# A graph layer on 512 nodes: node 4p+k in partition p instead of nodes spread over four 32-partition bands

**Trace summary.** How to read it: one execution, slowest core, us unless ns; L and a number is a source line. 1 busy time by engine, 2 the same in 40 slices (tenths; PEclk the granted TensorE clock), 3 DMA queues, 4 the chain that set the end, 5 groups by cost and what they waited for, 6 DMA issues and landing times.

```text
span 246.8 us, 4859 instructions
## 1 busy us (share of the span) xinstructions
PE 214.6 (87%) x934; PEld 160.8 (65%) x934; DVE 207.2 (84%) x428; ACT 165.8 (67%) x463; POOL 181.0 (73%) x192
## 2 busy tenths in 40 slices
PE   0398099799999999999999999999999999999930
PEld 0154068468686878787787778787878687877820
DVE  0226268899999999999999999999999999999761
ACT  2227262978869696859694969687885969593601
POOL 3001388797969899969898898989996989796110
PEclk9999869999999999999999999999999999999995
DMA  6999999998999998999999998999899999701011
GB/s 136 191 214 200 195 206 193 201 166 190 186 223 187 213 207 180 195 223 198 169 216 201 222 192 197 201 217 206 184 186 229 189 202 195 130 0 43 3 44 42
DMA packets 63015, 43.01 MB, mean 174 GB/s; under 512 B 4192, under 2 KB 54752, under 8 KB 63008
## 3 DMA queue, kind: packets, MB, share of 16 engines
q1 hardware_dynamic: 62880, 42.68, 93.5%
q0 software_dynamic: 128, 0.26, 0.5%
HBM read 38.73 MB, written 4.19 MB: 174 GB/s over the span
## 4 chain that ended last, share of the span: by engine, by line
PE 38%; SPq 20%; DMA 12%; issue 11%; DVE 8%; ACT 7%; POOLq 0%; DVEq 0%; ACTq 0%
SPq L202 17%; DMA xs<-in_x_dram 8%; PE rel_ps L657 6%; DMA blocks<-in_adj_dram 5%; PE rel_ps L658 4%; PE rel_ps L659 4%; PE y_ps L657 3%; DVE best L422 3%; PE y_ps L659 3%; PE y_ps L658 3%; PE z_ps L658 3%; PE z_ps L659 3%; PE z_ps L657 3%; PE rel_ps L741 2%; ACT a_hi L257 2%
## 5 line engine op out<-in xcount | busy, mean ns | idle before, releaser
L550 POOL TENSOR_TENSOR a_lo<-a,a_hi 128x512 fp32r<-128x512 f32 x60 | 76.3, 1293 | 1.6 <-ACT a_hi L257 1.6
L375 DVE STREAM_TRANSPOSE at<-blocks 128x512 f32<-128x512 f32 x64 | 44.0, 692 | 14.3 <-DMA blocks<-in_adj_dram 14.3
L267 ACT ACTIVATE at_hi<-at 128x512 fp32r<-128x512 f32 x64 | 40.9, 640 | 2.9 <-DVE at L375 2.9
L257 ACT ACTIVATE a_hi<-a 128x512 fp32r<-128x512 f32 x64 | 39.5, 617 | 4.8 <-DMA a<-in_adj_dram 4.8
L557 POOL TENSOR_TENSOR at_lo<-at,at_hi 128x512 fp32r<-128x512 f32 x30 | 38.2, 1295 | 1.4 <-ACT at_hi L267 1.4
L564 POOL TENSOR_TENSOR x_lo<-xs,x_hi 128x512 fp32r<-128x512 f32 x15 | 21.2, 1415 | 21.3 <-ACT x_hi L277 21.3
L277 ACT ACTIVATE x_hi<-xs 128x512 fp32r<-128x512 f32 x15 | 9.5, 632 | 39.8 <-DMA xs<-in_x_dram 39.8
L425 DVE TENSOR_TENSOR best<-rel_ps,best 128x512 f32<-128x512 f32 x48 | 32.9, 685 | 2.8 <-PE rel_ps L741 1.6
L285 ACT ACTIVATE o<-t,shift,rstd 128x128 f32<-128x128 f32 x62 | 25.7, 483 | 12.9 <-DVE shift L468 12.6
L594 POOL TENSOR_TENSOR rstd<-var_eps,neg_half 128x4 f32<-128x4 f32 x16 | 16.3, 1021 | 14.1 <-DVE var_eps L462 14.1
L657 PE MATMUL y_ps<-at_hi,x_hi 128*128 128x512 f32 x60 | 26.3, 438 | 0.0
(11 more groups left out here) (74 smaller groups left out, 510.2 us busy)
## 6 DMA issues: line engine op xcount, KB each, us to landing
a<-in_adj_dram SPq DMA_DIRECT2D x64, 256.0 KB, 4.8
blocks<-in_adj_dram SPq DMA_DIRECT2D x64, 256.0 KB, 8.3
xs<-in_x_dram SPq DMA_DIRECT2D x64, 64.0 KB, 6.1
out_dram<-o SPq DMA_DIRECT2D x64, 64.0 KB, 2.7
w<-in_w_dram SPq DMA_DIRECT2D x1, 448.0 KB, 10.8
bias<-in_b_dram SPq DMA_DIRECT2D x4, 64.0 KB, 5.8
tables<-in_tables_dram POOLq DMA_DIRECT2D x1, 194.5 KB, 4.0
w_edge<-in_w_dram POOLq DMA_DIRECT2D x1, 56.0 KB, 5.4
```

Of the source, the lines that this page charges most:

```text
L257: act.activation(a_hi[odd][:, j, :], a[odd][:, j, :], ACT.Copy, accum_out=sums[odd][:, j:j + 1]).then_inc(a_hi_done, 1)
L267: act.activation(at_hi[odd][:, k, :], at[odd][:, k, :], ACT.Copy, accum_out=sums[odd][:, C + k:C + k + 1]).then_inc(at_hi_done, 1)
L375: dve.transpose(at[odd][:, k, :], blocks[odd][:, :, k * Q:(k + 1) * Q]).then_inc(at_tr, 1)
L550: pool.tensor_tensor(a_lo[odd][:, j, :], a[odd][:, j, :], a_hi[odd][:, j, :].bitcast(F32), ALU.subtract).then_inc(a_lo_done, 1)
```

**Timings so far.**

- time, median of 3 runs: 248.46 us (247.34 to 248.65)
- span of the profiled execution: 246.8 us
- TensorE matmul busy (PE): 214.6 us, 87%
- VectorE busy (DVE): 207.2 us, 84%
- ScalarE busy (ACT): 165.8 us, 67%
- GpSimd busy (POOL): 181.0 us, 73%
- loads and stores by the main queue: 42.68 MB in 62880 packets, 93.5% of 16 engines' span

**Reference program.**

```python
def _L0_gnn_ref(features, A1, A2, W, W_edges, b):
    eye = jnp.zeros_like(A1) + jnp.eye(N, dtype=A1.dtype)
    shifted = jnp.roll(eye, 1, axis=0)
    A_fwd = [A1, A2, shifted]
    A_list = A_fwd + [jnp.swapaxes(a, 1, 2) for a in A_fwd]
    A_list.append(eye)
    A = jnp.stack(A_list, axis=0)
    HW = jnp.einsum('bnf,rfo->rbno', features, W[:, :F]) + jnp.einsum('rd,rdo->ro', W_edges, W[:, F:])[:, None, None, :]
    AHW = jnp.einsum('rbnm,rbmo->rbno', A, HW)
    return jnp.max(AHW, axis=0) + b

x = _layernorm(x + _L0_gnn_ref(x, adj, adj, L0_gnn_W, L0_gnn_W_edges, L0_gnn_b), axis=-1)
```

**Modification.** Node 4p+k now lies in partition p, chunk k, so four nodes that follow each other in memory lie in one partition. Adjacency, x, bias and output move in one whole-width transfer each (the adjacency's `blocks` still in four). Since a chunk is now every fourth node, the column reorderings become accesses with a step of four elements: the stream transpose reads `blocks` with that step, the split of the transposed x writes (and VectorE reads) with it, and the last maximum writes elements 128 apart in groups of four. The transposed x in PSUM is now written contiguously.

```diff
-    x_d = x.rearrange("g (q k c) f -> g q c k f", q=4, c=Q)
-    adj_d = adj.rearrange("g (q k c) m -> g q c k m", q=4, c=Q)
-    out_d = out.rearrange("g (q k c) f -> g q c k f", q=4, c=Q)
-    bias_d = b.rearrange("(q k c) o -> q c k o", q=4, c=Q)
+    x_d = x.rearrange("g (p k) f -> g p k f", k=C)
+    adj_d = adj.rearrange("g (p k) m -> g p k m", k=C)
+    out_d = out.rearrange("g (p k) f -> g p k f", k=C)
+    bias_d = b.rearrange("(p k) o -> p k o", k=C)
...
+        def by_chunk(tile):
+            return tile[:].rearrange("p (n k) -> p k n", k=C)
+
+        def chunks_of(tile):
+            return tile[:].rearrange("p (k n) -> p k n", k=C)
...
-                four(a[odd], adj_d[graph], a_in[odd])
+                sp.dma_start(a[odd][:], adj_d[graph]).then_inc(a_in[odd], 16)
                 after(sp, at_tr, C * (graph - 1))
                 four(blocks[odd], blocks_d[graph], blocks_in[odd])
...
-                four(xs[odd], x_d[graph], x_in[odd])
+                sp.dma_start(xs[odd][:], x_d[graph]).then_inc(x_in[odd], 16)
...
-                for q in range(4):
-                    sp.dma_start(out_d[graph][q], o[odd][q * Q:(q + 1) * Q]).then_inc(stored[odd], 16)
+                sp.dma_start(out_d[graph], o[odd][:]).then_inc(stored[odd], 16)
...
-                act.activation(xt_hi[odd][:], xt_ps[:], ACT.Copy).then_inc(xt_hi_done, 1)
+                act.activation(by_chunk(xt_hi[odd]), chunks_of(xt_ps), ACT.Copy).then_inc(xt_hi_done, 1)
...
-                    act.activation(sum_rows[:].rearrange("p (q k c) -> p k q c", q=4, k=C)[:, k],
-                                   misc_ps[:, 0:P].rearrange("p (q c) -> p q c", q=4), ACT.Copy,
+                    act.activation(by_chunk(sum_rows)[:, k], misc_ps[:, 0:P], ACT.Copy,
                                    scale=chunk_mask[:, k:k + 1]).then_inc(sum_rows_done, 1)
...
-                dve.transpose(at[odd][:, k, :], blocks[odd][:, :, k * Q:(k + 1) * Q]).then_inc(at_tr, 1)
+                dve.transpose(at[odd][:, k, :], blocks[odd][:].rearrange("p i (c k) -> p k i c", k=C)[:, k]
+                              ).then_inc(at_tr, 1)
...
-                dve.tensor_tensor(xt_lo[odd][:], xt_ps[:], xt_hi[odd][:].bitcast(F32),
+                dve.tensor_tensor(by_chunk(xt_lo[odd]), chunks_of(xt_ps), by_chunk(xt_hi[odd]).bitcast(F32),
                                   ALU.subtract).then_inc(xt_lo_done, 1)
...
-                    nodes = "p (q k c) -> p q k c"
-                    op = dve.tensor_tensor(best_by_chunk[:].rearrange("p (k q c) -> p q k c", k=C, q=4),
-                                           ps.rearrange(nodes, q=4, k=C), best[:].rearrange(nodes, q=4, k=C),
-                                           ALU.max)
+                    op = dve.tensor_tensor(best_by_chunk[:].rearrange("p (k n) -> p n k", k=C),
+                                           ps.rearrange("p (n k) -> p n k", k=C),
+                                           best[:].rearrange("p (n k) -> p n k", k=C), ALU.max)
...
-                    op = pe.transpose(xt_ps[:].rearrange("p (q k c) -> p k q c", q=4, k=C)[:, k], xs[odd][:, k, :],
-                                      ident)
+                    op = pe.transpose(xt_ps[:, k * P:(k + 1) * P], xs[odd][:, k, :], ident)
```

More of the change, by code:

```diff
@@ L216, in load @@
                 after(sp, y_mm, graph - 1)
-                four(xs[odd], x_d[graph], x_in[odd])
+                sp.dma_start(xs[odd][:], x_d[graph]).then_inc(x_in[odd], 16)
             def store(odd, graph):
                 after(sp, o_done, C * (graph + 1))
-                for q in range(4):
-                    sp.dma_start(out_d[graph][q], o[odd][q * Q:(q + 1) * Q]).then_inc(stored[odd], 16)
-            four(xs[0], x_d[0], x_in[0])
-            four(a[0], adj_d[0], a_in[0])
+                sp.dma_start(out_d[graph], o[odd][:]).then_inc(stored[odd], 16)
+            sp.dma_start(xs[0][:], x_d[0]).then_inc(x_in[0], 16)
+            sp.dma_start(a[0][:], adj_d[0]).then_inc(a_in[0], 16)
             four(blocks[0], blocks_d[0], blocks_in[0])
@@ L228, in _ @@
             load(1, 1)
-            four(bias, bias_d, bias_in)
+            sp.dma_start(bias[:], bias_d).then_inc(bias_in, 16)
             load(0, 2, after_first=True)
@@ L243, in _ @@
                     sp.wait_ge(done, before + n + 1)
-                    sp.dma_start(out_d[GRAPHS - 1][:, :, j], o[1][:, j, :]).then_inc(stored[1], 16)
-            for s in stored:
-                sp.wait_ge(s, 64 * (GRAPHS // 2))
+                    sp.dma_start(out_d[GRAPHS - 1][:, j], o[1][:, j, :]).then_inc(stored[1], 16)
+            sp.wait_ge(stored[0], 16 * (GRAPHS // 2))
+            sp.wait_ge(stored[1], 16 * (GRAPHS // 2 - 1 + C))
         @block.scalar
@@ L253, in split_a @@
                 if j == 0:
-                    act.wait_ge(a_in[odd], 64 * (half + 1))
+                    act.wait_ge(a_in[odd], 16 * (half + 1))
                     after(act, z_mm, g - 1)
@@ L271, in split_xt @@
                 act.wait_ge(xt_tr, 2 * half + odd + 1)
-                act.activation(xt_hi[odd][:], xt_ps[:], ACT.Copy).then_inc(xt_hi_done, 1)
+                act.activation(by_chunk(xt_hi[odd]), chunks_of(xt_ps), ACT.Copy).then_inc(xt_hi_done, 1)
             def round_x(half, odd):
-                act.wait_ge(x_in[odd], 64 * (half + 1))
+                act.wait_ge(x_in[odd], 16 * (half + 1))
                 after(act, y_mm, 2 * half + odd - 1)
@@ L282, in normalize @@
                 act.wait_ge(shift_done, g + 1)
-                after(act, stored[odd], 64 * half)
+                after(act, stored[odd], 16 * half)
                 for j in chunks:
@@ L535, in _ @@
             negative_shift(GRAPHS // 2 - 1, 1)
-            dve.wait_ge(stored[1], 64 * (GRAPHS // 2 - 1))
+            dve.wait_ge(stored[1], 16 * (GRAPHS // 2 - 1))
             dve.wait_ge(shift_done, GRAPHS)
@@ L585, in add_bias @@
                 g = 2 * half + odd
-                pool.wait_ge(x_in[odd], 64 * (half + 1))
+                pool.wait_ge(x_in[odd], 16 * (half + 1))
                 after(pool, t_done, g - 1)
@@ L618, in step @@
                     if not late:
-                        pool.wait_ge(bias_in, 4 * 16)
+                        pool.wait_ge(bias_in, 16)
                         add_bias(half, odd)
@@ L632, in transpose_x @@
                 g = 2 * half + odd
-                pe.wait_ge(x_in[odd], 64 * (half + 1))
+                pe.wait_ge(x_in[odd], 16 * (half + 1))
                 after(pe, xt_lo_done, g)
                 for k in range(C):
-                    op = pe.transpose(xt_ps[:].rearrange("p (q k c) -> p k q c", q=4, k=C)[:, k], xs[odd][:, k, :],
-                                      ident)
+                    op = pe.transpose(xt_ps[:, k * P:(k + 1) * P], xs[odd][:, k, :], ident)
                 op.then_inc(xt_tr, 1)
@@ L681, in step @@
                 else:
-                    pe.wait_ge(a_in[odd], 64)
+                    pe.wait_ge(a_in[odd], 16)
                 after(pe, zt_lo_done, g)
```

**Predicted.** The prediction took TensorE and VectorE as both without slack in the steady stretch: 248.5 + 36 (accesses) - 5 (start), about 280 us. The range ran from a small price on VectorE to slightly more than two columns per element.

**After the run.** New time over old: 1.108, so slower.

The changed kernel takes 275.45 us (median of 4 runs, 274.82 to 275.52) against 248.52 us before; the ratio is 1.108 (95% interval 1.105 to 1.111). The profiled executions have spans of 273.6 and 246.8 us, a difference of 26.8 us.

The account below looks back on a forecast made before the run.

Parts of the forecast that it names:

- No slack on VectorE: Steady stretch: VectorE is busy about 97% of each period, so work added to it lengthens the period, less 0.4 us slack.
- The size of one access: Six VectorE instructions per graph with non-adjacent elements: each grows by nothing to about 0.53 us; bet 36 of 42 us.
- The start: Start of the kernel: one transfer of x instead of four pieces gives back about 5 us of TensorE's 6.60 us idle.
- DMA in the steady stretch: Steady stretch: taking work from the DMA queues does not shorten the period, since TensorE's 13.27 and 12.82 us stay.

**Why the prediction was right.**

The prediction was about 280 us, in a range that reached from a small price on VectorE to slightly more than two columns' time per element; measured were 275.45 us.

**The main cause** of the 26.9 us is VectorE's access with non-adjacent elements. Six instructions of a graph (four transposes, the last maximum, the low part of the transposed x) went from 674 to 692 ns to 1087 to 1099 ns, 2.44 us per graph together, on an engine that was already busy for 12.80 of the 13.10 us that a graph took in the middle of the execution (its period). With these three kinds of access put back and the whole-width transfers kept, the kernel took 241.6 us; with the accesses alone and the four transfers kept, 283.8 us. So the accesses make 34 to 35 us, and the transfers give back 7 to 8.

**No slack on VectorE: right.** The step from "an instruction grows" to "the period grows" was read from busy time of VectorE and TensorE, 97% and 98% of the period. VectorE's instructions grew by 2.80 us a graph (2.44 by the accesses, 0.36 by others), and the period by 2.61 us; the little idle time that VectorE had, 0.30 us, took up the rest.

**The size of one access: right in kind, somewhat too dear.** No row of the kernel before showed such an access, so it was bounded between nothing and a second column time per element, 0.53 us an instruction, with a bet on most of it. Measured are 0.40 to 0.41 us. That makes 0.79 ns for each of 512 elements, about three quarters of the 1.03 ns that a column costs. The prediction had 36 us over 15 periods; the trace has 34.0 us over the 13 periods in the middle and 32.5 us over all 15. How near that is, is in part luck: 0.36 us a graph, about 5 us in all, came from instructions that the prediction did not look at. The Trainium skill, "Vector Engine (DVE) Microarchitecture Reference", section 5.2, states 1.73 ns a column instead of 1.05 for one source hopping 4 KiB every element, by which an estimate came to 269 us. Here the extra is 0.79 ns instead of its 0.68, and the estimate is 6 us too low.

**The start: right.** About 5 us were expected from a shorter load of x, for which TensorE idled 6.60 us in the start; it idles 2.31 us after the change. The first graph's last maximum came 4.2 us earlier (34.44 instead of 38.65 us), and 5.4 us earlier with the transfers alone changed. Not foreseen were 1.5 us less in the first period after it and 1.5 us less behind the last maximum.

**DMA in the steady stretch: right in what came out, its reason not settled.** Lighter transfers were expected to gain nothing there, since TensorE's time stays. The queue's share fell from 93.5% to 65.8% of the DMA engines' span. With the transfers alone changed the mean period was 13.20 us against 13.16. But VectorE filled 99% of that kernel's middle periods, because the low part of the transposed adjacency took longer there too (1289 ns instead of 812). What lighter transfers would give without that is open.

**What the prediction did not see: the meeting with GpSimd.** An untouched instruction, the low part of the transposed adjacency (`at_lo`), went from 812 to 1476 ns, twice a graph, because in the middle of the execution it now runs wholly beside GpSimd's subtractions. Two tiny instructions of the layer norm lost 444 and 526 ns as they, too, met GpSimd at other moments. The net of 0.36 us a graph was small here by luck of the timing. For `at_lo` the cause was shown by cutting GpSimd's subtractions to a sixteenth: it fell to 682 ns and the changed kernel to 253.3 us, with the stepped accesses still at 1.08 to 1.09 us. For one of the tiny ones it is only read from the trace, in one graph before and one after, where it ends when GpSimd's subtraction ends. How much of the 27 us would be left if the two engines had met as before wasn't tried by itself; by the sum of the period, as an estimate, the accesses are 2.44 of the 2.80 us of longer instructions.

**What to carry to other kernels.**

A layout that makes transfers wide moves the reordering to a compute engine; price it on the engine that is full, per period, and not by the packets saved. Here DMA was 93.5% busy, and making it lighter shortened the start and the end alone, while VectorE, busy for 12.80 us of a 13.10 us period, turned 2.80 us of longer instructions into a period longer by 2.61 us. Then look at which instructions of two engines will meet after the change: cutting GpSimd's work gave the changed kernel 22 us back, though no stepped access became cheaper. Reading every second float32 element was free for the transpose and every fourth was not, so a layout that leaves pairs or a step of two may keep wide transfers without the price; that was measured for the transpose's read alone, not as a whole kernel.

**What the hardware showed that was not expected.**

- For the transpose's read the price is set by how far neighbours lie, not by whether they are adjacent. In one kernel, transposes of 128x512 float32 took 700 ns for pairs eight elements apart, 682 ns for a step of two, 1081 ns for a step of four and 702 ns for runs of 32. The Trainium skill, "SBUF — State Buffer", section "Specifications (TRN2)", speaks of 16-byte lines and at least two hits per line for full bandwidth; the step of two (two hits in 16 bytes) and the step of four (one) agree. "Vector Engine (DVE) Microarchitecture Reference", section 5.2, of the same Trainium skill asks for two adjacent words; the step of two contradicts it for this instruction, and the measurement decides.
- Writes and reads cost alike here: 407 ns extra for a transpose that reads with the step, 402 ns for a maximum that writes 128 elements apart. The low part of the transposed x, which both reads one operand and writes with the step, paid once, 413 ns. ScalarE paid as well: the high part of the transposed x, written with a step of four, took 1119 ns after the change instead of 623. ScalarE had room, busy for 10.7 of 15.7 us; with this write kept and VectorE's accesses put back the kernel took 241.6 us.
- VectorE's subtraction of two SBUF tiles takes 682 ns with GpSimd light and 1476 ns beside GpSimd's own subtractions, while VectorE's maxima, which read one operand from PSUM, stay at 690 ns in both. The Trainium skill, "GPSIMD Engine Reference", section 1, states contention for the shared SBUF interfaces with VectorE instructions that have two SBUF inputs; the two durations agree with it.
